# The end of a four-layer transformer kernel: the last LayerNorm behind the first output update, and the last batch stored in four pieces

## What was changed

On SyncE's queue the bias transfer and the store of batch 0 stand ahead of the transposes of the last batch's LayerNorm, where they stood behind them, and the last batch is stored block by block. On ScalarE the exponentials of the next batch's gates stand ahead of the high half of that LayerNorm. On VectorE the low half stands behind the ranking of batch 1 and the four updates of batch 0. The loops over the batches of the last layer are written out on SyncE, ScalarE and VectorE; TensorE and GpSimd are as they were.

```diff
@@ SyncE
-            flip_y(N_MIX + 3, 3)
-
             eng.wait_ge(x_new, X_MIX)
             eng.dma_start(bias[:, :], bias_in).then_inc(late_in, 16)
-            with eng.Fori(0, B) as b:
+            for b in range(B - 1):
                 eng.wait_ge(x_new, X_MIX + NT * b + NT)
-                eng.dma_start(out[bass.ds(b, 1)].rearrange("a (t p) d -> p (a t) d", p=P),
-                              cols(x, b * NT * D, NT * D).rearrange("p (t d) -> p t d", t=NT)).then_inc(stored, 16)
-            eng.wait_ge(stored, 16 * B)
+                eng.dma_start(out[b].rearrange("(t p) d -> p t d", p=P),
+                              x[:, b * NT * D:(b + 1) * NT * D].rearrange("p (t d) -> p t d", t=NT)).then_inc(stored, 16)
+                if b == 0:
+                    flip_y(N_MIX + 3, 3)
+            for t in range(NT):
+                eng.wait_ge(x_new, X_MIX + NT * (B - 1) + t + 1)
+                eng.dma_start(out[B - 1, t * P:(t + 1) * P], x[:, ((B - 1) * NT + t) * D:((B - 1) * NT + t + 1) * D]).then_inc(stored, 16)
+            eng.wait_ge(stored, 16 * (B - 1 + NT))
@@ ScalarE, mix_step
+                if not (isinstance(b, int) and b == B - 1):
+                    mix_gates(b + 1)
                 if ln is not None:
                     ln_hi_part(ln, 3)
-                if not (isinstance(b, int) and b == B - 1):
-                    mix_gates(b + 1)
@@ VectorE, mix_step
-                if ln is not None:
-                    ln_lo_part(ln, 3)
                 if not (isinstance(b, int) and b == B - 1):
                     mix_gates(b + 1)
                 for t in range(NT):
...
                     nc.vector.scalar_tensor_tensor(out=xb, in0=bank[MIX_BANKS[t]][:, :], scalar=PROJ, in1=xb,
                                                    op0=ALU.mult, op1=ALU.add).then_inc(x_new, 1)
+                if ln is not None:
+                    ln_lo_part(ln, 3)
@@ ScalarE and VectorE, end of the program
-            with act.Fori(1, B - 1) as b:
-                mix_step(b, None)
-            mix_step(B - 1, None)
+            mix_step(1, None)
+            mix_step(2, None)
+            mix_step(3, None)
```

More of the change, by code:

```diff
@@ L1226, in _ @@
             mix_step(0, N_MIX + 3)
-            with dve.Fori(1, B - 1) as b:
-                mix_step(b, None)
-            mix_step(B - 1, None)
+            mix_step(1, None)
+            mix_step(2, None)
+            mix_step(3, None)
         @block.gpsimd
```

## The program it belongs to

```python
x = x + hgrn(layernorm(x));  x = x + ffn(layernorm(x));  x = x + attention(layernorm(x))
# last layer, y = layernorm(x):
base = y @ W.T + b
logits = y @ gate_w.T + gate_b
topk_logits, topk_idx = top_k(logits, 2);  gates = softmax(topk_logits)
delta_all = einsum('ner,eor->neo', einsum('nd,erd->ner', y, lora_A), lora_B)
out = x + base + sum(take(delta_all, topk_idx) * gates)
```

## Where the time went without the edit

| | |
|---|---|
| time, median of 3 (lowest to highest) | 1505.23 us (1504.34 to 1508.77) |
| profiled execution, its own time / its span | 1506.65 us / 1504.8 us |
| busy: TensorE, VectorE, ScalarE, GpSimd | 95%, 56%, 37%, 35% |
| mean granted clock of TensorE | 0.981 |
| output stores: 4 of 1024 KB, median from issue to landing | 4.3 us |
| loads of x in pieces of 256 KB, the same | 3.7 us |
| last TensorE work ends / last update of x ends / span ends | 1499.3 / 1500.0 / 1504.8 us |

### Its profile

How to read it: one execution, slowest core, us unless ns; L and a number is a source line. 1 busy time by engine, 2 the same in 40 slices (tenths; PEclk the granted TensorE clock), 3 DMA queues, 4 the chain that set the end, 5 groups by cost and what they waited for, 6 DMA issues and landing times.

```text
span 1504.8 us, 27923 instructions
## 1 busy us (share of the span) xinstructions
PE 1422.8 (95%) x9088; PEld 752.7 (50%) x9088; DVE 846.3 (56%) x1501; ACT 562.9 (37%) x1159; POOL 523.1 (35%) x422
## 2 busy tenths in 40 slices
PE   5898988999999999999989999999999999998878
PEld 3343433444444444444455565666666656655434
DVE  6778763233323333454767566666666666787663
ACT  4354322221222222222445454454454454444200
POOL 1232310000000000000566666666666666655250
PEclk9999998999999999999999999999999999999989
DMA  6233211000010000121266445545545545455422
GB/s 240 49 77 73 53 29 64 21 21 21 21 42 21 21 21 25 34 66 46 53 120 116 93 97 114 108 98 115 108 98 115 106 100 110 85 119 110 80 61 84
DMA packets 312313, 114.17 MB, mean 76 GB/s; under 512 B 302416, under 2 KB 302416, under 8 KB 312272
## 3 DMA queue, kind: packets, MB, share of 16 engines
q1 hardware_dynamic: 312272, 113.66, 34.1%
HBM read 34.97 MB, written 4.19 MB: 26 GB/s over the span
## 4 chain that ended last, share of the span: by engine, by line
PE 74%; issue 10%; POOL 7%; DVE 4%; ACT 3%; DMA 1%; SPq 1%; POOLq 0%; ACTq 0%; DVEq 0%
PE bank L347 25%; PE bank L349 24%; PE bank L348 24%; POOL p_hl L1285 2%; POOL r_cos L1265 2%; SPq L294 1%; ACT y_h L665 1%; POOL ao_hl L1291 1%; POOL w_l L1271 1%; DMA stage<-w_in 1%; PE bank L472 1%; ACT p_e L752 1%; POOL sig_i L1245 1%; ACT w_h L741 1%; DVE stats L877 0%
## 5 line engine op out<-in xcount | busy, mean ns | idle before, releaser
L347 PE MATMUL bank<-yT_h,w_h 128*128 (+1 forms) x1040 | 397.9, 383 | 25.9 <-DVE u L968 11.5
L348 PE MATMUL bank<-yT_l,w_h 128*128 (+1 forms) x1040 | 397.8, 382 | 0.0
L349 PE MATMUL bank<-yT_h,w_l 128*128 (+1 forms) x1040 | 397.2, 382 | 0.0
L1285 POOL TENSOR_TENSOR p_hl<-p_e,p_hl 128x512 f16<-128x512 f32 (+1 forms) x128 | 177.0, 1404 | 180.0 <-ACT p_hl L761 179.9
L1237 POOL TENSOR_TENSOR rstd<-var,minus_half 128x4 f32<-128x4 f32 x16 | 18.1, 1129 | 534.9 <-DVE var L885 534.7
L347 PEld LDWEIGHTS bank<-yT_h,w_h 128*128 (+1 forms) x1040 | 102.3, 98 | 148.9 <-DVE u L968 13.5
L931 DVE SCALAR_TENSOR_TENSOR x<-bank,x 128x512 f32 (+1 forms) x128 | 88.3, 690 | 142.0 <-PE bank L349 141.8
L349 PEld LDWEIGHTS bank<-yT_h,w_l 128*128 (+1 forms) x1040 | 102.5, 99 | 123.5 <-issue 3.9
L752 ACT ACTIVATE p_e<-bank,sneg 128x512 f32<-128x512 f32 (+3 forms) x256 | 131.3, 524 | 83.5 <-DVE sneg L1047 83.5
L1009 DVE SCALAR_TENSOR_TENSOR gated<-bank,silu_g 128x512 f32<-128x512 f32 x64 | 44.2, 691 | 206.6 <-PE bank L349 206.3
L348 PEld LDWEIGHTS bank<-yT_l,w_h 128*128 (+1 forms) x1040 | 102.4, 98 | 112.0 <-issue 2.8
(11 more groups left out here) (122 smaller groups left out, 2790.5 us busy)
## 6 DMA issues: line engine op xcount, KB each, us to landing
stage<-w_in SPq DMA_DIRECT2D x21, 768.0 KB, 4.3
stage<-w_in SPq DMA_DIRECT2D x20, 640.0 KB, 5.0
out<-x SPq DMA_DIRECT2D x4, 1024.0 KB, 4.3
x<-x_in SPq DMA_DIRECT2D x3, 1024.0 KB, 8.8
pT<-p_hl SPq DMA_TRANSPOSE x128, 3.7
x<-x_in SPq DMA_DIRECT2D x4, 256.0 KB, 3.7
aoT<-ao_hl SPq DMA_TRANSPOSE x64, 3.4
yT_h<-y_h SPq DMA_TRANSPOSE x60, 2.5
```

The source lines that it names most:

```text
L347: nc.tensor.matmul(dst, ah, bh, start=first, stop=False)
L348: nc.tensor.matmul(dst, ah, bl, start=False, stop=False)
L349: return nc.tensor.matmul(dst, al, bh, start=False, stop=last)
L1285: nc.gpsimd.tensor_tensor(pair[:, :, 1, :], p_e[:, e + lo:e + hi].rearrange("p (k c) -> p k c", c=P), pair[:, :, 0, :], ALU.subtract).then ...
```

## Forecast, written ahead of the run

The prediction took TensorE to bound this stretch, the end being set by when its last projections start. Its terms, 6.2 + 1.5 - 0.5 + 0.5 = 7.7 us gained, gave 1497.6 us, range 1494.6 to 1500.9.

## Timing with the edit

About level: a run takes 0.39% less time than it did.

| | before | changed |
|---|---|---|
| median of 7 runs each (lowest to highest) | 1506.94 us (1503.24 to 1509.42) | 1500.58 us (1498.19 to 1504.79) |
| ratio to before, 95% interval | 1 | 0.9961 (0.9943 to 0.9979) |
| profiled execution: its own time / span | 1506.65 / 1504.8 us | 1503.18 / 1501.4 us |

The change made the kernel faster by about 0.39%: 5.9 us, with an interval of 3.2 to 8.6 us.

What follows compares the result with a forecast made beforehand.

Steps and rivals of the forecast that it cites:

- The earlier first update: Before batch 1's base projection: with the bias early, TensorE starts near 1437.8 and not at 1443.97, 6.2 us gained.
- the price of ranking beside the bias adds: VectorE's ranking of batch 1's experts: 10.3 us beside GpSimd's adds against 5.0 us with GpSimd idle, ending near 1436.5.
- The clock: Matmuls behind TensorE's wait: hardly waiting, TensorE should keep most of its granted clock, another 1.5 us gained.
- The wait for xa of batch 1: TensorE at the projection needing xa, now behind the LayerNorm: a wait of 0 to 1 us, 0.5 us lost.
- The store: At the kernel's end: storing the last batch in four stores should save about 0.5 us.
- The transposes behind the 1 MB store of batch 0: LayerNorm transposes: if three times as long, 31 us for 10.4, they hold TensorE 11 us at the last routing, about 1508.5 us.

## Looking back

### Why the prediction was right in its direction, and which terms it mis-sized

The forecast was 1497.6 us, 7.7 us gained: 6.2 us by an earlier first output update, 1.5 us by a clock that stays up, 0.5 us lost to a wait for batch 1's xa, and 0.5 us gained by the smaller stores. The measured time is 1500.58 us, 5.9 us gained by the ratio (3.2 to 8.6) and 6.7 us between the two traces once they are lined up. The mechanism held, but none of the four terms came out at its size: 4.6, 0.0, none and 2.2 us were measured. The store's surplus made up for much of what the first two lacked, and that is luck: with all of the change but the last batch stored in one transfer, the kernel took 1502.85 us, outside the forecast's range of 1494.6 to 1500.9 us.

**The main cause of the gain.** In the kernel before, TensorE waits 7.5 us for VectorE's first output update, and that for the bias. It no longer does, because the bias transfer now starts at 1425.63 us, when attention's output is complete, and not behind the last LayerNorm's eight transposes; and because that LayerNorm stands behind the update. From TensorE's first gate transpose to the base projection of batch 1 it takes 16.98 us in place of 21.56 us. With this alone, and the last batch still stored in one transfer, the kernel took 1502.85 us beside 1506.85 us for the kernel before. The rest of the gain, 2.15 us, is the last batch's store in four pieces. With the bias early but the LayerNorm still ahead of the ranking (VectorE's fourteen instructions that choose the next batch's experts), the kernel took 1510.5 us beside 1506.85 us for the kernel before: bias adds and LayerNorm then collide, and TensorE waits 14.8 us.

**The earlier first update: 6.2 us forecast, 4.6 us measured. This is the step that failed.** The forecast took the price of ranking beside the bias adds, 10.3 us, from batch 2's ranking in the kernel before. There the adds ended at 1462.56 us, before the last two instructions, which took 0.43 and 0.69 us, the 0.69 us of a ranking without adds: the sign that the price was of a ranking only in part beside them. In the changed kernel the adds run beside the whole ranking, those two take 1.42 and 1.63 us, and it lasts 12.5 us, 2.2 us more. TensorE waits 3.3 us for its end. That the adds are the cause was shown by moving nothing but them. With those of batches 1 to 3 held until batch 0 was updated, the ranking took 7.6 us and the LayerNorm, now beside them, 11.5 us where the changed kernel had 5.8. Held behind the LayerNorm too, they took 7.6 and 4.75 us, and the kernel took 1493.5 us where the changed one took 1499.43 us.

The Trainium skill, "SBUF — State Buffer", section "Who interferes with whom", says that VectorE and GpSimd share a pair of ports which one instruction holds exclusively to its end, and that a VectorE instruction with two SBUF inputs contends for it with a GpSimd instruction that reads SBUF. One with at most one SBUF input does not, by the same section, unless it runs in a two-port mode, as a cast or a `tensor_scalar` can; a `tensor_reduce` on trn2 never does. On which instructions contend the traces agree. Beside the adds the comparison of two SBUF operands goes from 0.42 to 1.42 us, the cast from 0.43 to 1.42 us, and the LayerNorm's y_full from 0.55 to 1.37 us; the rank's reduction stays at 0.42 us, and the four updates of x, with one input in PSUM, take 2.48 us with or without adds beside them. That the loser waits for the whole of the other's instruction they don't show: an add starts every 1.23 us where VectorE doesn't contend (six in 7.38 us in the kernel before) and a comparison every 0.46 us without adds, but side by side the comparisons start every 1.40 us, less than the sum of 1.69.

**The clock: 1.5 us forecast, 0.0 us measured.** The forecast had TensorE hardly waiting, though by its own times (base projection at 1437.8 us, TensorE free at 1435.3 us) it would still have stood idle for about 2 us. It waited 3.3 us, was busy 0.65 us in 4.1 us, and the next matmuls started 0.43 us apart and not 0.22, at a granted clock of 0.63 in the mean, as behind the old wait. From the base projection to the last update it took 55.99 us, before the change 56.00. So this term hung on the first one: with the adds held so that no wait over 0.9 us was left, it took 54.02 us. The spell of low clock behind the wait is only part of that. The kernel before and the changed one both have two more, of about 1.7 us each, that begin within about 1 us of the end of the small matmuls (128x8) of batch 2's and batch 3's logits, with TensorE busy throughout. With the adds held only the last of the three was left. The forecast counted the first alone; why the later two come, and why the middle one went with the adds held, no run shows.

**The wait for xa of batch 1: 0 to 1 us forecast, 0.5 us in the sum; none measured.** xa (the gated low-rank product, which VectorE writes behind the LayerNorm) ended at 1450.68 us and TensorE came to the projection that needs it at 1452.15 us. But TensorE was late itself: where it came 3.8 us earlier and the LayerNorm ran beside adds, it waited 5.8 us.

**The store: 0.5 us forecast, 2.2 us measured.** The forecast's 0.5 us goes back to a 1 MB store (4.3 us) beside a 256 KB load of x (3.7 us), one of four issued within 1.5 us at the start of the program. The 256 KB stores landed in 2.1 us. The pieces in the kernel before, alone, shortened the time behind the last update from 4.83 to 2.60 us, and taking them out of the changed kernel brought 4.70 us back. Four such stores in the place of one are thus worth about 2.1 us.

**The transposes behind the 1 MB store of batch 0,** which the forecast feared could run three times as long and make the kernel slower, did no harm. Eight of them ran from 1447.14 to 1457.51 us, 10.4 us as before, and the logits that need them reach VectorE only at 1472.48 us.

What this also leaves open: the first stretch differed by 1.05 us between two executions of the same order of work (16.98 and 18.03 us), by where the first bias add fell (in the longer one it slowed the instruction ahead of the ranking too, 1.73 us for 0.69); how it is spread over many executions wasn't measured.

### What to carry to other kernels

Work on GpSimd was not free for VectorE here, even where no semaphore joins them: the ranking took 5.0 us without bias adds beside it and 12.5 us with them. Before moving such work earlier, count the VectorE instructions on the path that will run beside it, and price each at its duration beside GpSimd, to its end. If it can't be kept off them all, hold it until the instructions that the bottleneck waits for are done: 1493.5 us here, with the adds beside a ranking that had time to spare. Held only past the first victim, it cost as much at the next one (1502.96 us, where the changed kernel had 1500.58).

An instruction group's duration in a trace is a price only if its neighbours run as long as they will after the change: look where they stop. And the last store is worth cutting into pieces that follow the last updates: about 2.1 us here for three more transfers.

### What the runs showed of the hardware that was not expected

- VectorE instructions that contend with a run of GpSimd adds don't slow in proportion. An instruction of 0.42 us and one of 0.55 us both take 1.37 us, about as long as one add, while twelve adds took 16.49 to 17.70 us, 1.37 to 1.48 us each. With adds beside all of it, one of 0.69 us takes 1.63 to 1.76 us, and one of 0.19 us between 0.6 and 1.2. Where VectorE doesn't contend, an add starts every 1.23 us (six in 7.38 us in the kernel before). The two engines seem to take turns; that they alternate one for one is read from these durations and was not tested by itself.
- TensorE's granted clock fell to its lower level, 0.5, for about 3.5 us at a time not only behind waits but also with TensorE busy throughout, in the kernel before and in the changed one, about 1.7 us lost each time.
- Identical instructions ahead of the changed code reached it with a spread of 4.8 us between executions, as much as the whole change is worth. In two executions of the changed kernel the stretches behind that point repeated to 0.1 us; between kernels with the same order of work the first differed by up to 1.05 us and the second by up to 0.4 us.
